# Context turned in 32x32 blocks by VectorE, the bias added by GpSimd, u spread by transposes, and the last sum formed in DRAM by an accumulating DMA

## The diff under test

Five things change in what is done, and with them the order of some work.

- The context arrives a second time, in blocks (`ctx_blocks`, contiguous pieces of 32 floats), and VectorE transposes it in 32x32 blocks into PSUM; the eight transposes of TensorE go. The plain load of the context becomes four DMAs, with the tokens spread over the partitions in another order that fits the turned blocks.
- b_qv is no longer a matmul: GpSimd adds `b_rows` to `x1b` (two 128x512 additions for each item).
- u is spread with `transpose` in place of a matmul against the identity.
- SyncE stores x2 as soon as it is formed; GpSimd then issues a DMA that accumulates the gated y onto it in DRAM, in place of GpSimd's addition and the store of the sum. VectorE waits for that DMA before it writes the next y, and for the store of x2 before it writes the next x2.
- TensorE runs the first scores ahead of the turning of e, ScalarE and VectorE move xT's copy, the normalising of e and two splits accordingly; the first product of the similarity waits for its operands by halves; the split of the second half of cT comes after the moments of y.

```diff
             def load_blocks(b):
+                for q in range(R):
+                    sp.dma_start(ctx_blocks[q * BLK:(q + 1) * BLK].rearrange("t n c k -> t (n c) k"), cb[b, q])\
+                        .then_inc(blocks_loaded, 16)
+            def load_ctx(b):
+                for q in range(R):
+                    sp.dma_start(ctx_sb[q * BLK:(q + 1) * BLK], cv[b, q]).then_inc(ctx_loaded, 16)
...
                 if "att" in on and "xa" in on:
+                    wait_filled(sp, "cT1", i - 1)
+                    load_blocks(n)
                     sp.wait_ge(ctx_split, m + 1)
-                    sp.dma_start(ctx_sb[:], cv[n]).then_inc(ctx_loaded, 16)
-                if "ffn" in on:
+                    load_ctx(n)
+                if "xa" in on:
                     for t in range(TT):
-                        sp.wait_ge(out_ready, TT * l + t + 1)
-                        sp.dma_start(ov[l][:, t], x2[:, t, :]).then_inc(out_stored, 16)
+                        wait_drained(sp, f"h{t}", i)
+                        sp.dma_start(ov[m][:, t], x2[:, t, :]).then_inc(x2_stored, 16)
...
             def add_out(i, l, t):
                 wait_drained(pool, f"v{t}", i)
-                pool.tensor_tensor(x2[:, t, :], x2[:, t, :], y[:, t, :], ALU.add).then_inc(out_ready, 1)
+                pool.sem_inc(pool_passed, 1)
+                pool.wait_ge(x2_stored, 16 * TT * (l + 1))
+                pool.dma_start(ov[l][:, t], y[:, t, :], accum_op=ALU.add).then_inc(out_stored, 16)
...
                     root("x", p)
+                if "xa" in on:
+                    if isinstance(m, int) and m == 0:
+                        pool.wait_ge(small_loaded, 7 * 16)
+                    pool.wait_ge(x1b_copied, 16 * (m + 1))
+                    for t in range(TT):
+                        last = pool.tensor_tensor(x1b[:, t, :], x1b[:, t, :], b_rows[:], ALU.add)
+                    last.then_inc(x1b_ready, 1)
...
+                def turn_blocks(h):
+                    bank = BANK[f"cT{h}"]
+                    dve.wait_ge(drained[bank], fill_number(f"cT{h}", i) - 1)
+                    for c in range(2 * h, 2 * h + 2):
+                        at = (c % 2) * S
+                        last = dve.transpose(ps[bank][:, at:at + S].rearrange("p (n t) -> p n t", t=BLK),
+                                             ctx_blocks[:, :, c, :])
+                    last.then_inc(filled[bank], 1)
...
-                    wait(dve, out_ready, TT * l)
+                    wait(dve, out_stored, 16 * TT * l)
                     normalise("y", lambda t: y[:, t, :], lambda t: x2[:, t, :], l)
...
                     last.then_inc(ew_rest_f, 1)
+                    dve.wait_ge(blocks_loaded, 16 * R * (n + 1))
+                    turn_blocks(0)
+                    turn_blocks(1)
                 if "xa" in on:
-                    wait(dve, out_stored, 16 * TT * m)
-                    dve.wait_ge(x1b_copied, 16 * (m + 1))
+                    wait(dve, x2_stored, 16 * TT * m)
+                    dve.wait_ge(x1b_ready, m + 1)
                     add_features(0)
                     stats_y(0)
                 if "att" in on:
-                    psum_lo("cT", cT, cT_hi, 2, n, i)
+                    psum_lo("cT", cT, cT_hi, 2, n, i, (0,))
                 if "xa" in on:
                     add_features(1)
                     stats_y(1)
                     layernorm_moments("y", m)
+                if "att" in on:
+                    psum_lo("cT", cT, cT_hi, 2, n, i, (1,))
...
                     for t in range(TT):
-                        last = pe.matmul(dst[:, t * P:(t + 1) * P], u[:, t:t + 1].to_broadcast([P, P]), ident[:],
-                                         start=True, stop=True)
+                        last = transpose(dst[:, t * P:(t + 1) * P], u[:, t:t + 1].to_broadcast([P, P]))
...
                     for t in range(TT):
-                        pe.matmul(claim(f"h{t}", i)[:], per_row[:].to_broadcast([P, P]), b_pair[:], start=True, stop=False)
-                        features(t, hqT, lambda c: parts(wqv2, ALL, c, ALL), False)
+                        claim(f"h{t}", i)
+                        features(t, hqT, lambda c: parts(wqv2, ALL, c, ALL), False, True)
...
-                if "att" in on:
-                    pe.wait_ge(normed["e"], TT * (n + 1))
-                    turn("eT", lambda t, c: e[:, t, c * P:(c + 1) * P], i)
                 if "pre" in on:
                     wait_drained(pe, "xT0", i)
                     wait_drained(pe, "xT1", i)
                     score_passes(p, 0)
+                if "att" in on:
+                    pe.wait_ge(normed["e"], TT * (n + 1))
+                    turn("eT", lambda t, c: e[:, t, c * P:(c + 1) * P], i)
...
-                if "att" in on:
-                    pe.wait_ge(ctx_loaded, 16 * (n + 1))
-                    turn("cT", lambda t, c: ctx_sb[:, t, c * P:(c + 1) * P], i)
```

More of the change, by code:

```diff
@@ L38 @@
 R = H // G
+BLK = 32
+NB = S // BLK
 EPS = 1e-5
@@ L96, in build @@
         b_sim_col = sb("b_sim_col", [P, 1])
-        b_pair = sb("b_pair", [P, D], F32R)
-        per_row = sb("per_row", [P, 1], F32R)
+        b_rows = sb("b_rows", [P, D])
         w2_col = sb("w2_col", [P, C])
@@ L110, in build @@
         ctx_sb = sb("ctx_sb", [P, TT, D])
+        ctx_blocks = sb("ctx_blocks", [P, NB, C, BLK])
         xn = sb("xn", [P, TT, D + HD])
@@ L189, in build @@
         prev_ready = {n: sem(f"prev_{n}") for n in ("xk", "xr")}
-        b_hi, b_ready, rest_ready = sem("b_hi"), sem("b_ready"), sem("rest_ready")
+        rest_ready, x1b_ready, blocks_loaded = sem("rest_ready"), sem("x1b_ready"), sem("blocks_loaded")
         split["hc"] = hc_ready
@@ L195, in build @@
         pool_passed, dve_passed, sp_passed = map(sem, ("pool_passed", "dve_passed", "sp_passed"))
-        out_ready = sem("out_ready")
+        x2_stored = sem("x2_stored")
         neg_max_ready, a_exp, a_rsum_ready, a_normed, e_w1_ready, u_ready = map(
@@ L262, in _ @@
             xv = x.rearrange("b (t p) d -> b p t d", p=P)
-            cv = ctx_in.rearrange("b (t p) d -> b p t d", p=P)
+            cv = ctx_in.rearrange("b (t j q) d -> b q t j d", j=TT, q=R)
+            cb = ctx_in.rearrange("b (t n) d -> b t (n d)", n=NB).rearrange("b t (m q k) -> b q t m k", q=R, k=BLK)
             ov = out.rearrange("b (t p) d -> b p t d", p=P)
@@ L275, in load_staged, with load_blocks @@
                 sp.dma_start(stage[n % len(stage)], src).then_inc(stage_loaded[n % len(stage)], 16)
+            def load_blocks(b):
+                for q in range(R):
[4 more added lines that the diff above has]
+                    sp.dma_start(ctx_sb[q * BLK:(q + 1) * BLK], cv[b, q]).then_inc(ctx_loaded, 16)
             def step(i, on):
@@ L296, in step @@
                 if "att" in on:
[L297 to L300, removed]
+                    wait(sp, x1_done, n)
                     sp.dma_start(x_res[:], xv[n]).then_inc(x_res_loaded, 16)
                 if "att" in on and "xa" in on:
+                    wait_filled(sp, "cT1", i - 1)
+                    load_blocks(n)
                     sp.wait_ge(ctx_split, m + 1)
-                    sp.dma_start(ctx_sb[:], cv[n]).then_inc(ctx_loaded, 16)
-                if "ffn" in on:
+                    load_ctx(n)
+                if "xa" in on:
                     for t in range(TT):
-                        sp.wait_ge(out_ready, TT * l + t + 1)
-                        sp.dma_start(ov[l][:, t], x2[:, t, :]).then_inc(out_stored, 16)
+                        wait_drained(sp, f"h{t}", i)
+                        sp.dma_start(ov[m][:, t], x2[:, t, :]).then_inc(x2_stored, 16)
                 if isinstance(i, int) and i == -1:
@@ L312, in step @@
                         load_staged(k)
-                    sp.dma_start(ctx_sb[:], cv[0]).then_inc(ctx_loaded, 16)
+                    load_blocks(0)
+                    load_ctx(0)
                 if isinstance(i, int) and i == 0:
@@ L331, in _ @@
             pool.memset(prev[:, :, 0:1], 0.0).then_inc(consts_ready, 1)
-            pool.memset(x_res[:, 0, 0:1], 2.0 / P).then_inc(consts_ready, 1)
             pool.wait_ge(ident_zero, 1)
@@ L344, in _ @@
             pool.dma_start(w1_row[:], w_sim[0:D].partition_broadcast(P)).then_inc(small_loaded, 16)
-            pool.dma_start(x1[:, 0, :], b_qv.partition_broadcast(P)).then_inc(small_loaded, 16)
+            pool.dma_start(b_rows[:], b_qv.partition_broadcast(P)).then_inc(small_loaded, 16)
             pool.dma_start(b_sim_col[:], b_sim.partition_broadcast(P)).then_inc(small_loaded, 16)
-            pool.wait_ge(consts_ready, 6)
+            pool.wait_ge(consts_ready, 5)
+            ov = out.rearrange("b (t p) d -> b p t d", p=P)
             def root(n, b):
@@ L384, in step @@
                 if "xa" in on:
-                    pool.wait_ge(ctx_loaded, 16 * (m + 1))
+                    pool.wait_ge(ctx_loaded, 16 * R * (m + 1))
```

(40 more changed lines are left out.)

## What the kernel has to compute

```python
x = x + attn(layernorm(x))                # causal self attention, 16 heads of 32
e = layernorm(x)                          # "encoder_hc"
Sim = (e @ w1)[:, :, None] + (ctx @ w2)[:, None, :] + einsum('bid,bjd->bij', e * w3, ctx) + b_sim
A = softmax(Sim, axis=2)
hq_hat = einsum('bij,bjd->bid', A, ctx)
Batt = softmax(max(Sim, axis=2), axis=1)
hc_hat = broadcast(einsum('bi,bid->bd', Batt, e))
x = x + concat([e, hq_hat, e * hq_hat, e * hc_hat], -1) @ W_qv + b_qv      # x2
y = layernorm(x)
x = x + sigmoid(xr @ W_r) * (square(relu(xk @ W_k)) @ W_v)   # xr, xk: y mixed with y of the token before
```

## The kernel as it stood

| what | value |
|---|---|
| measured, median of 3 (lowest to highest) | 1887.97 us (1886.8 to 1888.04) |
| the profiled execution's own time | 1887.11 us |
| span of the profile | 1885.4 us |
| TensorE (PE) busy | 1817.3 us, 96% |
| PE weight loads (PEld) busy | 1518.6 us, 81% |
| VectorE (DVE) busy | 1381.7 us, 73% |
| ScalarE (ACT) busy | 984.4 us, 52% |
| GpSimd (POOL) busy | 631.2 us, 33% |
| granted TensorE clock from 100 to 1800 us | 1.00 of full speed |
| two successive starts of the load of x for a next item | 900.84 and 957.35 us |
| start of the write of the layernormed y in a step of the loop | 902.05 us |
| mean time from issue to landing, store of a half item of the output | 2.0 us |

### Profiler output for the unedited kernel

The page is one execution under the profiler, slowest core; times in us unless marked ns, Lnnn a source line. Parts: engine busy times, 40 slices in busy tenths (PEclk is TensorE's granted clock), DMA queues, the critical chain, the costliest instruction groups (busy, mean ns, idle before and its releaser), DMA issues. The chain is left out here.

```text
span 1885.4 us, 40953 instructions
## 1 busy us (share of the span) xinstructions
PE 1817.3 (96%) x14960; PEld 1518.6 (81%) x14960; DVE 1381.7 (73%) x2867; ACT 984.4 (52%) x1716; POOL 631.2 (33%) x690
## 2 busy tenths in 40 slices
PE   5799999999999999999999999999999999999987
PEld 3588888888888888888888888888888888888876
DVE  3677777777777777777777777777777777777763
ACT  4465545565545565545565545465545465545442
POOL 2334333334333334233334233334233334233320
PEclk8899999999999999999999999999999999999998
DMA  6111110111110111110111110111110111110100
GB/s 210 48 46 56 44 43 35 47 54 56 44 47 30 50 50 56 44 49 29 50 50 56 44 54 24 50 50 56 44 56 22 53 47 56 44 56 22 46 18 17
DMA packets 44086, 92.08 MB, mean 49 GB/s; under 512 B 3488, under 2 KB 3488, under 8 KB 44064
## 3 DMA queue, kind: packets, MB, share of 16 engines
q1 hardware_dynamic: 43744, 91.24, 13.7%
q0 software_dynamic: 320, 0.53, 0.1%
HBM read 58.20 MB, written 16.78 MB: 40 GB/s over the span
## 5 line engine op out<-in xcount | busy, mean ns | idle before, releaser
L352 POOL TENSOR_TENSOR rstd<-var,neg_half 128x2 f32<-128x2 f32 x96 | 81.8, 852 | 612.2 <-DVE var L659 612.1
L360 POOL TENSOR_SCALAR_AFFINE_SELECT probs<-probs 128x512 f32<-128x512 f32 x256 | 156.6, 635 | 225.7 <-ACT probs L455 225.7
L420 ACT ACTIVATE area_m<-tmp 128x512 fp32r<-128x512 f32 x128 | 80.9, 632 | 282.9 <-DVE tmp L707 253.0
L455 ACT ACTIVATE probs<-ps_scores,neg_shift 128x1536 f32<-128x1536 f32 x128 | 196.8, 1538 | 0.6 <-PE ps_scores L945 0.6
L409 POOL TENSOR_TENSOR area_e<-tmp,area_e 128x512 fp32r<-128x512 f32 x64 | 81.3, 1290 | 269.8 <-ACT area_e L420 269.8
L895 PE MATMUL D<-wqv_hi,area_x 128*128 128x512 f32 x512 | 169.4, 392 | 0.0
L895 PE MATMUL D<-wqv_hi,area_e 128*128 128x512 f32 x512 | 166.1, 395 | 0.0
L420 ACT ACTIVATE area_k<-tmp 128x512 fp32r<-128x512 f32 x128 | 80.6, 630 | 142.5 <-DVE tmp L707 134.0
L726 DVE TENSOR_TENSOR x<-D,x1b 128x512 f32<-128x512 f32 x64 | 44.3, 692 | 109.7 <-PE D L895 109.7
L895 PE MATMUL T<-area_m,wkT_hi 128*128 128x256 f32 x512 | 98.6, 293 | 16.3 <-DVE area_m L644 14.1
L895 PEld LDWEIGHTS D<-wqv_hi,area_x 128*128 128x128 f32 x512 | 96.1, 188 | 21.1
(11 more groups left out here) (192 smaller groups left out, 4974.7 us busy)
## 6 DMA issues: line engine op xcount, KB each, us to landing
e<-in_x SPq DMA_DIRECT2D x32, 512.0 KB, 3.9
ctx_sb<-in_ctx SPq DMA_DIRECT2D x32, 512.0 KB, 3.4
x_res<-in_x SPq DMA_DIRECT2D x32, 512.0 KB, 4.6
x1b<-x SPq DMA_DIRECT2D x32, 512.0 KB, 3.3
out<-x SPq DMA_DIRECT2D x64, 256.0 KB, 2.0
wqv<-in_L_xattn_W_qv SPq DMA_DIRECT2D x4, 512.0 KB, 8.0
x1b<-in_L_ffn_W_k SPq DMA_DIRECT2D x1, 512.0 KB, 4.3
y<-in_L_ffn_W_k SPq DMA_DIRECT2D x1, 512.0 KB, 6.8
```

The lines of the kernel that those rows point to most:

```text
L352: pool.tensor_tensor(rstd[n], var[n], neg_half[:], ALU.pow).then_inc(rstd_done[n], 1)
L360: last = pool.affine_select(out=diag, in_=diag, compare_op=ALU.is_ge, fill=0.0, base=0, pattern=[[0, R], [1, P]], channel_multiplier=-1)
L420: return act.activation(dst, src, ACT.Copy)
L455: act.activation(probs[:], ps_scores[:, :, 0:3 * P], ACT.Exp, bias=neg_shift[:], scale=SCALE)\
```

## On the chip

New time over old: 0.976, so faster.

The kernel after takes 1842.61 us (median of 4, 1841.41 to 1843.88), beside 1888.01 us for the kernel before: a ratio of 0.976, 95% interval 0.9743 to 0.9777, 45.4 us less. The profiled execution took 1841.41 us, with a span of 1839.7 us.

A forecast was written before the change was run, and what follows sets the result against it. The prediction took TensorE as the bound, busy for 1685 of 1700 us in the steady stretch. From 1888 us it took 46 us for what leaves TensorE's stream and added 3 us at the ends: 1845 us, range 1830 to 1866 us.

The forecast's parts named there:

- main sum: TensorE's stream: context transposes, bias matmuls and half of u's spreading leave it, 1.45 us a step, times 32 items 46 us.
- The two large terms: TensorE's stream, each step: eight context transposes leave, 0.79 us, and two bias matmuls at 0.23 us each, 0.46 us.
- The term for u: Spreading of u on TensorE: four instructions become two, at about 0.1 us each, so 0.2 us a step goes.
- What was added on the other engines: Work added on VectorE and GpSimd in each step: lies mostly in gaps, VectorE's block transposes being 1.8 us a step.
- The 2.31 us of idle time: VectorE's idle time before it adds the features: place for four block transposes, 0.4 to 0.5 us each, 1.8 us a step.
- the chain from the last features to the split of xk: From the last features to the split of xk in each step: keeps its length and what TensorE does meanwhile.
- The swap of one pair of additions for another and two DMA issues: GpSimd: one pair of additions, 2.98 us, gives way to another pair and two DMA issues; idle two thirds of the time.
- The way to the other side: Accumulating DMA or its awaited store delays y's next write, stalling TensorE; 3 us a step gives about 1935 us; slower 0.08.
- The step on the ends: Start and end of the run: 128 B pieces delay weights and the last accumulating DMA lands later, 3 us added.

## Review

### Why the prediction was right, and which of its steps were off

**The cause.** The kernel became 45.4 us faster (1888.0 to 1842.6 us, ratio 0.976, interval 0.9743 to 0.9777) because three things left TensorE's instruction stream, which is the limit of the kernel: it is busy for 99% of the steady stretch at the full granted clock (1.00), before and after. The parts, tried one by one, add up: the context transposes put back into the kernel after, with VectorE's left out, cost 0.90 us a step, the bias taken from the kernel before saved 0.51 us, the spreading of u 0.12 us; together 1.53 us, and the loop's step fell by 1.50 us, from 56.47 to 54.97 us. As whole runs they are 26.7, 17.4 and 3.6 us, 47.7 us in all. TensorE's busy time fell by 45.4 us, as much as the time.

**The limit and the main sum.** The prediction, 1845 us with a range from 1830 to 1866 us, took what leaves TensorE in each step times 32 items. For the context (0.79 us) and the bias (0.46 us) it took the time from the start of the removed group to the start of the next, for u two instructions at 0.1 us each (0.2 us), 46 us in all. The two large terms were right in kind and somewhat small. For the context, 0.90 us was measured, as the matmuls behind the transposes also take longer: a pair takes 0.54 us from its start to that of its successor there, and 0.45 us where no transposes come first. For the bias, 0.51 us was measured; the stretch from the first matmul of the features to the transposes that turn xn is 5.45 us with the bias on GpSimd, and was 5.97 us with it on TensorE, where the bias matmuls are part of it. The misses partly cancel: the two large terms were together 0.16 us a step too small and the one for u 0.08 us too large, so that 1.45 us stand beside the measured 1.50.

**The term for u was too large.** It was put at 0.2 us, on the view that half of the instructions is half of the time at 0.1 us each. Alone it saved 0.12 us a step and 3.6 us of the run (ratio 0.9981, interval 0.9972 to 0.999). The group went from 0.45 to 0.30 us, and the group behind it grew by 0.06 us (0.35 to 0.41 us from its start to the next).

**What was added on the other engines cost nothing in the loop.** This was forecast and held, and the traces show how little of it was for free. VectorE's four block transposes took 1.43 us a step, less than the 1.8 us put down for them. The 2.31 us of idle time that they were to fill lay between the forming of ew and the addition of the features. After the change none is left there. VectorE's idle time is now ahead, 3.67 us (1.20 us before) in which it waits for ScalarE's copy of eTf, and the group stands behind that wait. With the transposes done twice, which is 1.47 us more for an engine that is busy for 78% of the span, the kernel took 1861.56 us, 0.63 us more a step. So the place was nearly full: the forecast was right here with under a microsecond to spare. The forecast that the chain from the last features to the split of xk keeps its length held too: from VectorE's second addition of the features to its write of y are 2.85 us before and 2.86 us after, and TensorE's waits for that split are 14.1 and 14.2 us in the whole run.

**GpSimd.** The swap of one pair of additions for another and two DMA issues cost nothing in the loop, as forecast. What the prediction did not see is that the two engines slow each other. While GpSimd adds the bias, two of VectorE's four weighted sums of e take 1.51 us in place of 0.48; their mean went from 482 to 1000 ns. The accumulating DMA took GpSimd's other pair of additions away, and with it the stretching of the low part of the merged weights, whose mean fell from 1649 to 683 ns; with the additions put back into the kernel after, it is the normalising of e that is stretched, from 546 to 1413 ns in the mean. In the loop none of this is on TensorE's path; in the first step with cross attention the stretched sums are on it. The Trainium skill, page "SBUF — State Buffer", section "Who interferes with whom", says that a VectorE instruction with two SBUF inputs contends with a GpSimd instruction that reads SBUF, and that VectorE's two-port modes contend with GpSimd. By that rule the two-input sums are exposed, and so is the normalising of e where it runs in such a mode, and the traces agree: the sums at 1.51 for 0.48 us, a pair of normalisings at 2.86 for 1.01 us. That the normalising does run in a two-port mode is inferred from this; no run shows the mode.

**The accumulating DMA was off the path.** The way to the other side was that it would hold y beyond its next write. The trace after leaves about 12 us: the two DMAs are issued by 918.45 us (at 916.64, in 1.81 us), land a median 4.3 us after issue, and the next y is written at 934.57 us. Put back to an addition and a plain store, the kernel took 1841.46 us (ratio to the kernel before 0.9753, interval 0.9738 to 0.9767), which cannot be told from the change as it was made. The Trainium skill, page "DMA: Bandwidth & Descriptors", section "Rules for kernel authors", says that an accumulate reads its destination and writes it later with nothing to hold the bytes in between, and asks for a wait on the earlier DMA; the kernel has that wait, and no run here was without it.

**The step on the ends was wrong in its parts.** 3 us were added there, for weights delayed by small pieces and for a last DMA that lands late. Up to the first load of x in the loop 0.4 us were gained instead, and 3.2 us behind the last. The end lost nothing to the accumulating DMA: with an addition and a plain store in its place that last part takes 190.9 us, with it 190.7 us. The weights were not delayed either: TensorE first turns those staged in `x1b` at 26.70 us, before at 32.10 us. This comes with the move of the bias, after which the SyncE queue no longer waits for the copies of b before it loads the later weights: the kernel before with only the bias moved is at 26.64 us, and with only u changed at 31.83 us. Nearly all of these 5.4 us were lost again, in two places. At 59.02 us TensorE has waited 4.27 us for ScalarE's exponentials (before 0.78 us, behind the transposes of the context; 2.35 us with these put back) and is still 5.3 us ahead, so that the work taken away there became waiting. The product of probs behind it then takes 2.72 us in place of 1.44 us, as it falls into a stretch at the lower clock (0.50) which the kernel before had left by then, and the lead is 4.1 us. Then, in the first step with cross attention, GpSimd's addition of the bias stretches two sums of VectorE by 1 us each, and TensorE waits for 2.71 in place of 0.83 us for what follows them, as it does for 2.86 us in the kernel before with only the bias moved. Its mean granted clock from 84 to 90 us is 0.51 where it was 1.00 in the kernel before, and the feature products take 8.11 us where 5.45 is usual, about 2.7 us more; 0.1 us of the lead is left. Outside these places both kernels have long stretches at the lower clock in the head (the mean is 0.50 from 30 to 64 us before, 0.60 from 26 to 64 us after). At the measured 1.50 us a step 32 items would have saved 48 us, 2.6 us more than the 45.4 us of the run. That the 3 us put down for the ends come near this is chance: they stood for other things.

**The new order of the work is not what made it faster.** This was no step of the prediction, but was my own theory afterwards: that with the old order VectorE's new work would cost 0.5 us a step and the kernel 1858 us. It took 1839.09 us (ratio 0.9747, interval 0.9731 to 0.9763), with a step of 54.99 us. The order as a whole moves nothing in the loop, because both splits of cT are done by 928.77 us, and TensorE has the last feature product ready at 928.85 us, so the second addition of features at 928.88 us and the chain of y behind it are not put off. Whether the 3.5 us between the medians is real stays open, as the intervals overlap.

### What to carry to other kernels

Where one engine is busy for 99% of the steady stretch, price a removed group by the distance from its start to the start of the next group, not by its mean duration (0.23 and not 0.39 us for a 512-column matmul here), and look at what the groups behind it do: here a transpose group cost 0.11 us more than its own hold, and a shortened one gave back 0.06 us less. Work moved to another engine is free only as far as there is idle time behind the wait on which it depends; the share of busy time doesn't tell (VectorE at 78% had 0.8 us of room in a step of 55 us, with 3.67 us of idle time just on the wrong side). Parts of a change that touch engines off the path can be left out of the sum where the trace shows idle time behind them, but check it for two engines that slow each other, as this eats the room of the next change.

### What the runs showed of the hardware

- In a wait of 2.71 us of TensorE in the head the granted clock fell (1.00 from 82 to 84 us, 0.56 from 84 to 85 us); its mean from 84 to 90 us was 0.51, with 512-column matmuls 0.43 us apart; behind a wait of 0.83 us at the same place in the kernel before, the clock stayed at 1.00 and they were 0.23 us apart. A hidden delay of VectorE so cost twice where TensorE had no other work.
- A weighted sum on VectorE (two inputs in SBUF, 128x256) took 0.48 us without and 1.51 us beside a GpSimd addition of two SBUF tensors; a pair of 128x512 `tensor_scalar` took 1.01 us and 2.86 us. GpSimd's pair of additions took 2.71 to 2.98 us beside VectorE in all of these.
- VectorE's transpose of 128x256 float32 from SBUF to PSUM in 32x32 blocks took 0.43 us, and four in a row 1.43 us. The blocks need the context as 128 B pieces: 512 KB of them in four DMAs landed a median 5.5 us after each issue, and DMA packets of the run under 512 B went from 3,488 to 139,168, and no run loads the context without them. The parts of the change that left TensorE add up to 1.53 us a step where the step fell by 1.50 us, so a cost is not seen.
- An accumulating DMA of 256 KB from SBUF onto DRAM landed 4.3 us after issue, a plain store of the same size 2.0 us after; its issue held GpSimd for 0.9 to 1.0 us.
